# Two of four incidence loads moved from SyncE's queue to ScalarE's

**Profiler page.** One profiled execution on the slowest core, in us unless ns is written; L12 is line 12 of the kernel. 1 busy time (PEld: TensorE's weight loads), 2 busy tenths in 40 slices (PEclk: granted clock), 3 DMA queues, 4 the chain that ended last, 5 costly groups with the idle time before them and its releaser, 6 DMA issues.

```text
span 126.4 us, 2590 instructions; the slowest of 8 cores (124.6 to 126.4 us)
## 1 busy us (share of the span) xinstructions
PE 116.6 (92%) x888; PEld 112.3 (89%) x888; DVE 97.7 (77%) x277; ACT 88.5 (70%) x175; POOL 85.2 (67%) x141
## 2 busy tenths in 40 slices
PE   6938999999999999999999999999999999998820
PEld 6928989889989999999999999999999999996710
DVE  0847988999899998698584845863878869899981
ACT  4248965588365862959657997679798798997740
POOL 5143859175988969999975973439945558797360
PEclk9999999998899999999999999999999999999997
DMA  4789953840435022000000000000000000000044
GB/s 105 197 289 298 332 196 93 184 140 3 169 85 163 3 83 83 8 0 0 0 5 0 3 0 0 5 0 0 0 0 5 0 0 0 0 8 0 0 166 169
DMA packets 6301, 8.82 MB, mean 70 GB/s; under 512 B 528, under 2 KB 3600, under 8 KB 6288
## 3 DMA queue, kind: packets, MB, share of 16 engines
q1 hardware_dynamic: 6288, 8.66, 22.4%
HBM read 6.56 MB, written 2.10 MB: 68 GB/s over the span
## 4 chain that ended last, share of the span: by engine, by line
PE 85%; DMA 5%; ACT 3%; issue 1%; POOL 1%; SPq 1%; DVE 1%; POOLq 1%
PE ps L331 62%; PE ps L457 9%; DMA cur<-in_x_dram 5%; PE ps L547 5%; PE ps L556 4%; PE ps L468 1%; PE ps L523 1%; PE ps L365 1%; ACT big_low L709 1%; PE ps L622 1%; SPq L277 1%; ACT op_high L795 1%; POOLq L108 1%; POOL small L1315 1%; ACT rows_high L678 0%
## 5 line engine op out<-in xcount | busy, mean ns | idle before, releaser
L1231 POOL TENSOR_TENSOR rows_low<-cur,rows_high 128x512 fp32r<-128x512 f32 x16 | 19.1, 1193 | 9.1 <-ACT rows_high L684 5.6
L984 DVE TENSOR_TENSOR op_low<-ps,op_high 128x512 fp32r<-128x512 f32 x18 | 12.3, 685 | 6.2 <-ACT op_high L722 6.0
L722 ACT ACTIVATE op_high<-ps 128x512 fp32r<-128x512 f32 x18 | 10.7, 593 | 5.3 <-PE ps L331 5.2
L1315 POOL TENSOR_TENSOR small<-small,minus_half 128x2 f32<-128x2 f32 x19 | 13.2, 693 | 0.4 <-DVE small L1022 0.4
L1231 POOL TENSOR_TENSOR op_low<-hid,op_high 128x512 fp32r<-128x512 f32 x7 | 9.2, 1311 | 5.3 <-ACT op_high L691 5.3
L665 ACT ACTIVATE cur<-tmp,small 128x256 f32<-128x256 f32 x16 | 8.8, 596 | 0.7 <-POOL small L1323 0.6
L1314 POOL TENSOR_TENSOR small<-small,minus_one 128x2 f32<-128x2 f32 x15 | 2.9, 195 | 7.4 <-DVE small L1022 3.9
L1299 POOL TENSOR_TENSOR tmp<-cur,vectors 128x512 f32<-128x512 f32 x4 | 5.4, 1348 | 3.5 <-DVE vectors L856 3.5
L765 ACT ACTIVATE hid<-hid 128x512 f32<-128x512 f32 x8 | 5.0, 629 | 3.8 <-DVE hid L993 2.3
L756 ACT ACTIVATE ps<-ps,raw_W 128x256 f32<-128x256 f32 x10 | 4.1, 444 | 4.7 <-PE ps L331 4.7
L939 DVE TENSOR_SCALAR_CACHE_REDUCE op_high<-adj 128x256 fp32r<-128x256 f32 x8 | 3.0, 414 | 5.4 <-DMA adj<-in_adjT_dram 5.4
(11 more groups left out here) (206 smaller groups left out, 442.9 us busy)
## 6 DMA issues: line engine op xcount, KB each, us to landing
adj<-in_adjT_dram SPq DMA_DIRECT2D x4, 256.0 KB, 4.8
cur<-in_x_dram SPq DMA_DIRECT2D x4, 256.0 KB, 8.9
h_blocks<-raw_W SPq DMA_DIRECT2D x4, 256.0 KB, 2.3
raw_W<-h_blocks SPq DMA_DIRECT2D x4, 256.0 KB, 3.8
out_dram<-hid SPq DMA_DIRECT2D x8, 128.0 KB, 1.9
raw_C<-in_C_dram SPq DMA_DIRECT2D x3, 256.0 KB, 9.5
raw_W<-in_W_columns_dram SPq DMA_DIRECT2D x1, 518.0 KB, 7.9
raw_W<-in_W2T_dram SPq DMA_DIRECT2D x1, 512.0 KB, 9.9
```

The lines of the kernel that those rows point to most:

```text
L722: nc.scalar.activation(op[q][0][:, :, :], bank[q][0], ACT.Copy).then_inc(sc_done[q], 1)
L984: nc.vector.tensor_tensor(op[q][1][:, :, :], bank[q][0], f32(op[q][0][:, :, :]), ALU.subtract).then_inc(dv_done[q], 1)
L1231: return nc.gpsimd.tensor_tensor(dst, whole, f32(high), ALU.subtract)
L1315: nc.gpsimd.tensor_tensor(col(q, RS), mv(q)[:, :, 1], minus_half[:, :], ALU.pow)\
```

**Old kernel.**

| what | value |
|---|---|
| median of 3 runs | 126.85 us (126.51 to 126.97) |
| profiled execution, its own time | 128.19 us |
| its span on the slowest core (core 1) | 126.4 us |
| spans of cores 0 to 3 | 125.2, 126.4, 124.6, 125.5 us, median clock 0.985 |
| spans of cores 4 to 7 | 126.2, 126.3, 126.0, 126.1 us, median clock 0.974 |
| busy on core 1 | TensorE 92%, VectorE 77%, ScalarE 70%, GpSimd 67% |
| moved over core 1's span | 8.82 MB, 70 GB/s on average, 105 and 197 GB/s in the first two of 40 slices, 289 to 332 in the next three |

**Task.**

```python
def reference(x, adj, ...):
    # hypergraph convolution:  H = (adj != 0);  w = adj's first row
    #   Be = 1 / H.sum(axis=1);  Dn = 1 / (H @ w)
    #   conv(x, W, b) = Dn * (H @ (Be * (H.T @ (x @ W.T)))) + b
    #   y = conv(layer_norm(relu(conv(x, W1, b1))), W2, b2) + x
    x = _layernorm(x + _L0_gnn_ref(x, adj, ...))
    # three graph convolutions adj @ (x @ W) + b, relu after the first two
    x = _layernorm(x + _L1_gnn_ref(x, adj, ...))
    # relu(concat([x, adj @ x / deg]) @ W.T)
    x = _layernorm(x + _L2_gnn_ref(x, adj, W))
    # attention: exp(leaky(tanh(...))) * adj, rows rescaled, then A @ x @ w
    x = _layernorm(x + _L3_gnn_ref(x, adj, w, a))
    return x
```

**Modification.** ScalarE, as its first work, ahead of its table load, issues the loads of the incidences of graphs 0 and 3. They raise the same semaphores as before. SyncE's list loses these two; the order of its other steps is unchanged.

```diff
 ORDER_SP = """
-    adj/2 adj/0 x/0 adj/3 adj/1 W1 x/2 b1 W2 x/1 C2 C1 x/3 vectors h_away/0 WT h_home/0 C3 h_away/1 h_away/2
-    h_home/1 h_home/2 w h_away/3 h_home/3 store0/2 store0/0 store1/2 store1/0 store0/1 store1/1 store1/3 store0/3
+    adj/2 x/0 adj/1 W1 x/2 b1 W2 x/1 C2 C1 x/3 vectors h_away/0 WT h_home/0 C3 h_away/1 h_away/2 h_home/1 h_home/2 w
+    h_away/3 h_home/3 store0/2 store0/0 store1/2 store1/0 store0/1 store1/1 store1/3 store0/3
 """
...
+            nc.scalar.dma_start(a_buf[0][:, :, :].rearrange("p t f -> p (t f)"), adjT[0, :, :])\
+                .then_inc(adj_in[0], 16)
+            nc.scalar.dma_start(a_buf[3][:, :, :].rearrange("p t f -> p (t f)"), adjT[3, :, :])\
+                .then_inc(adj_in[3], 16)
+
             act.wait_ge(ones_set, 1)
             nc.scalar.activation(first_exp[:, :], ones[:, 0:1], ACT.Exp).then_inc(table_loaded, 1)
```

**Forecast.** The prediction took the start of TensorE's long run to bound the kernel. Core 1 would win 1.4 us, but slower-clocked cores only a few tenths and set the time: 126.85 - 0.4 = 126.4 us, range 125.3 to 127.4.

**Outcome.** The edit cost 1.1% of the run time.

The changed kernel took 128.47 us (median of 4 runs, 128.37 to 128.98) against 126.91 us (126.51 to 127.34) for the kernel before in the same comparison: a ratio of 1.0114, 95% interval 1.0081 to 1.0146. It is slower by about 1.5 us. Ratios and their intervals leave out executions in a slower state of the chip, so in the experiments they need not equal the quotient of two medians.

The account below looks back on a forecast made before the run.

Parts of the forecast that it names:

- the first incidence "a few tenths later" on every core: Graph 2's incidence, sharing DMA engines with graph 0's, lands a few tenths later than 3.58 us; every core starts near 10.4.
- TensorE's long run: The one long run of TensorE work from about 11 us on; the change acts only through when it begins.
- the 3.58 us to which it added its tenths: Landing time of graph 2's incidence in the kernel before, expected to grow by a few tenths with shared DMA engines.
- the start of 10.14 us which it raised: When TensorE's long run began on core 2 in the kernel before; forecast to rise to about 10.4 us.
- The gain that it counted on: x of graph 0, issued about 0.4 us earlier, lands earlier; slower-clocked die's cores win only a few tenths.
- the first products at the 2.9 us they took before: TensorE's first products on core 2, after graph 2's incidence lands, took 2.91 us before the long run.
- The base of the sum: Time before of 126.85 us less 0.4 us; the slower-clocked die's cores, at 126.0 to 126.3 us, set the time.
- The slower side that it named: x of graph 0, interleaved with both moved loads, lands about 0.7 us later: 127.5 us; slower by over 0.5%, chance 0.20.
- Time won or lost ahead of TensorE's long run reaches the end: Cores 1 and 2: starts of the long run differ by 1.66 us, spans by 1.8 us, so early wins last.
- the delay of ScalarE's table load cost nothing: At ScalarE's start, the table load delayed behind the moved loads' issue costs nothing, as ScalarE idles afterwards.

**Why the prediction was wrong.**

The main cause of the slowdown: the load that the kernel needs first, graph 2's incidence, now starts in the same instant as another one. With the change it landed at 3.9 to 4.2 us on one core of each pair and at 4.7 to 5.4 us on the other; starting ScalarE's queue 0.4 us later, with nothing else changed, brought it back to 3.3 to 4.2 us on every core and the kernel from 1.14% (95% interval 0.81 to 1.46) to 0.36% (0.02 to 0.69) above the kernel before. Lateness costs without a second queue as well: with one queue and graph 0's incidence put ahead of it, the same load landed at 4.1 to 5.1 us and the kernel was 0.50% (0.11 to 0.88) slower.

- **The step that failed: the first incidence "a few tenths later" on every core.** The prediction saw that two queues share the DMA engines, and put the price at a few tenths of a microsecond on all cores alike, with TensorE's long run starting at 10.4 us. That held on one core of each pair, where it started at 10.1 to 10.9 us. On the partners, where the load landed at 4.7 to 5.4 us, it started at 11.4 to 12.95 us. Against the kernel before the run started 0.4 to 1.4 us earlier on three cores and 0.1 to 2.1 us later on five, and the time is that of the slowest of eight. The mean of the eight spans rose too, from 124.7 us in 14 executions of the kernel before to 125.2 us in the four with the change. The prediction also took the 3.58 us to which it added its tenths from core 1, and the start of 10.14 us which it raised from core 2, where the load had landed at 3.97 us. With the change the bytes were unevenly spread in each pair; one pair, 2.5 to 4 us (last column: GB/s):

```profile
core 0: us, PE busy (x) PEld busy (x) DVE busy (x) ACT busy (x) POOL busy (x), PEclk, DMA share, GB/s
2.50:4.00 1.50, 1.50 (x9) 1.50 (x9) 0.00 (x0) 0.64 (x2) 0.03 (x1) 1.00 0.93 268
...
core 1: us, PE busy (x) PEld busy (x) DVE busy (x) ACT busy (x) POOL busy (x), PEclk, DMA share, GB/s
2.50:4.00 1.50, 1.50 (x9) 1.50 (x9) 0.00 (x0) 0.65 (x2) 0.03 (x1) 1.00 1.01 351
```

  From 0.7 to 4 us the cores of a pair moved 135 to 143 and 185 to 208 GB/s with the change, and within 7% of each other before. With the second queue started 0.4 us later three pairs still stood at 131 to 153 against 202 to 206 GB/s and the fourth at 197 against 149, with most of the loss gone. So the uneven sharing alone is not the price; it costs where it meets the first load.

  The Trainium skill says, in "HBM Reference", section "Specifications (TRN2)", that the two cores of a domain share its bandwidth and that with both streaming each gets about the same share. The loss by pairs agrees with shared bandwidth, though no run shows that a pair here is such a domain; the even share does not hold here, 268 against 351 GB/s.

- **The gain that it counted on.** It expected a few tenths from x of graph 0, issued 0.5 us earlier. Over the eight cores x landed at 7.1 us on average, against 7.0 us before: the earlier issue won nothing while graph 3's load was issued beside it. Graph 3's incidence, issued 0.9 us earlier, landed 0.4 us earlier on average.

- **A term that was missing: TensorE's clock.** The prediction counted the first products at the 2.9 us they took before. On core 0 with the change, TensorE idled 1.57 us between its 20 opening products and its first real ones, and 16 products took 3.81 us. In a run with graph 0's load alone moved, the granted clock stood at 0.50 while four products took 1.06 us, against 0.75 us at 1.00. With the opening products raised from 20 to 32 the late landings stayed, the first products kept the 0.75 us, and the loss fell from 1.14% to 0.50%. So the slow clock made up about half of the bill, an estimate, as the interval of the 0.50% is 0.22 to 0.77. The late load and the slow clock behind it are not two separate sums: either repair took more than half, because without the delay there is little idle time. Nor did the clock strike every late core: in the profiled execution of the change cores 0 and 2 had slow products, cores 4 and 6 the usual 0.75 us.

- **The base of the sum.** The prediction took the spans of the slower-clocked die, 126.0 to 126.3 us, as what would set the time. Those came in part from a stretch between 16 and 40 us (0.90 to 0.91 mean clock on that die) in one execution that took 128.19 us where the median is 126.85. With the change the dies' medians are 124.8 and 125.0 us, and the die plays no part.

- **The slower side that it named** was x of graph 0, interleaved with both moved loads and 0.7 us late, for 127.5 us. The time came out on that side, by another way: with only graph 0's load moved x landed at 4.95 to 6.79 us, against 6.01 to 8.23 us with both, and the kernel took 128.92 us, no better than with the whole change.

- **What held.** Time won or lost ahead of TensorE's long run reaches the end: on core 3 the run started at 10.08 us and the span was 123.7 us, on core 0 it was 12.95 and 126.3 us, 2.9 us against 2.6. Core 4 is the exception: its run started at 11.56 us, but TensorE stood again for the late weights of the first layer, and its span was the longest, 126.6 us. And the delay of ScalarE's table load cost nothing: ScalarE then idled for another 2.2 to 3.7 us.

The Trainium skill says, in "DMA: Bandwidth & Descriptors", section "Issuing engines are not separate DMA queues", that transfers run on the same 16 DMA engines and interleave whoever starts them, and that starting them from several engines saves only the time to issue. The runs agree: with both loads issued at 2.26 and 2.67 us on the otherwise empty second queue, for 132.53 us, the first landed at 9.7 to 11.0 us, beside the weights that SyncE had issued at 2.12 us.

Not shown: what decides which core of a pair is late, and through what the two hold each other up. Core 4, which ended last in the profile, waited for the first layer's weights, which landed at 13.18 us there and at 10.2 to 11.3 us elsewhere; why was not tried.

**What to carry to other kernels.**

A second DMA queue buys earlier issue, not more bandwidth: from 0.7 to 4 us a core moved 168 GB/s on average with the change and 173 before. Give the one load that everything waits for a head start of a few tenths of a microsecond before another queue starts, and put loads in the order of their need over all queues together. Here a head start only took most of the loss back; no kernel with a second queue was faster than the one without. Read every core's span, not the slowest core's page alone: in the profiled execution of the change the mean of the eight spans was 125.1 us, and the time was that of the four cores at 125.4 to 126.6 us. Where opening products are there to raise TensorE's clock, size them by the latest arrival of the first operand; a change that delays it by a microsecond can cost two, as on core 0 of the changed kernel (1.2 us later than on core 1, then 0.9 us of slow products).

**What was not expected of the hardware.**

- Two loads of 256 KB that started together at 0.74 us landed within 0.2 to 1.2 us of each other on the same core, yet the first of them 0.5 to 1.3 us apart between the two cores of a pair; with a start 0.37 us apart on the two queues the first landed nearly as if alone (3.3 to 4.2 us, 3.2 to 4.0 us in the kernel before).
- The two cores of a pair moved nearly the same with one queue loading (178 and 180 GB/s on cores 2 and 3 from 0.7 to 4 us) and 135 against 208 with two.
- Loads landed nearly in the order of their issue over both queues together. A load at 2.26 us on an idle queue took 8.2 us, as long as its neighbour in time on the full one (7.6 us).
- Idle time did not always bring TensorE's slow products. On core 4 of the changed kernel the opening products ended at 4.91 us, TensorE idled 1.59 us, and the first four took 0.74 us; on core 0 they ended at 5.63 us, the idle time was 1.57 us, and the first four took 1.23 us.
